# Batch 0's preparation divided among the engines, heads 0 to 7 first

**Profile.** One profiled execution on the slowest core, in us unless ns is written; L12 is line 12 of the kernel. 1 busy time (PEld: TensorE's weight loads), 2 busy tenths in 40 slices (PEclk: granted clock), 3 DMA queues, 4 the chain that ended last, 5 costly groups with the idle time before them and its releaser, 6 DMA issues.

```text
span 2257.3 us, 36088 instructions
## 1 busy us (share of the span) xinstructions
PE 2106.0 (93%) x12938; PEld 1078.4 (48%) x12938; DVE 1744.7 (77%) x2524; ACT 1671.1 (74%) x3241; POOL 960.9 (43%) x1173
## 2 busy tenths in 40 slices
PE   5599955999999999999999999999999999998997
PEld 4489843444444344434434443444444333345886
DVE  7677645888888888988888898889888898726674
ACT  5566644288888888788888878888887887854663
POOL 5767422381482474067236505822661101104441
PEclk9799987799999999999999999999999999999998
DMA  7544413525334335434433544344343434113331
GB/s 257 172 136 150 146 33 85 94 39 128 62 68 105 77 72 117 73 77 100 95 68 64 116 81 79 77 95 85 60 99 62 87 63 113 35 29 102 134 131 48
DMA packets 138178, 209.49 MB, mean 93 GB/s; under 512 B 30671, under 2 KB 95439, under 8 KB 137744
## 3 DMA queue, kind: packets, MB, share of 16 engines
q1 hardware_dynamic: 129936, 189.53, 36.0%
q0 software_dynamic: 7680, 16.87, 2.1%
q10 hardware_dynamic: 384, 0.79, 0.2%
HBM read 129.66 MB, written 72.01 MB: 89 GB/s over the span
## 4 chain that ended last, share of the span: by engine, by line
PE 80%; DVE 11%; ACT 3%; issue 3%; DMA 1%; POOL 1%; ACTq 0%; SPq 0%; POOLq 0%; DVEq 0%
PE PS L1006 20%; PE PS L990 19%; PE PS L973 12%; PE PS L917 6%; DVE NMX L2030 5%; PE PS L948 3%; PE PS L735 3%; PE PS L886 3%; PE PS L887 3%; PE PS L888 3%; PE PS L870 2%; PE PS L872 2%; PE PS L871 2%; PE PS L1013 1%; DVE ST L1585 1%
## 5 line engine op out<-in xcount | busy, mean ns | idle before, releaser
L2030 DVE TENSOR_REDUCE NMX<-PS 128x1 f32<-128x1024 f32 x1024 | 1222.1, 1219 | 242.9 <-PE PS L973 236.8
L1403 ACT ACTIVATE PB<-PS 128x512 f32<-128x512 f32 x2048 | 1098.0, 605 | 209.9 <-PE PS L990 196.2
L990 PE MATMUL PS<-QF,KF 51*128 51x512 f32 x2048 | 792.2, 462 | 6.0 <-ACT SQ L1358 3.0
L973 PE MATMUL PS<-KF,QF 49*128 49x512 f32 x2048 | 706.0, 444 | 19.4 <-DVE NMX L2030 14.1
L990 PEld LDWEIGHTS PS<-QF,KF 51*128 51x128 f32 x2048 | 325.5, 184 | 553.7 <-ACT PB L1403 310.9
L1006 PE MATMUL PS<-PB,V 128*17 128x512 f32 x4096 | 540.5, 600 | 0.2
L973 PEld LDWEIGHTS PS<-KF,QF 49*128 49x128 f32 x2048 | 314.0, 187 | 146.8 <-DVE NMX L2030 88.3
L2361 POOL TENSOR_TENSOR R1R<-R,HI 128x512 fp32r<-128x512 f32 x60 | 76.8, 1280 | 197.5 <-ACT R L1369 197.5
L1793 DVE TENSOR_TENSOR HLR<-HL,HHR 128x512 fp32r<-128x512 f32 x128 | 92.0, 720 | 87.0 <-ACT HHR L1332 80.8
L886 PE MATMUL PS<-W2H,HLR 128*128 128x256 f32 x512 | 143.0, 279 | 0.0
L888 PE MATMUL PS<-W2H,HHR 128*128 128x256 f32 x512 | 141.7, 277 | 0.0
(11 more groups left out here) (313 smaller groups left out, 3068.2 us busy)
## 6 DMA issues: line engine op xcount, KB each, us to landing
W<-in_w SPq DMA_DIRECT2D x32, 1024.0 KB
QF<-qs SPq DMA_DIRECT2D x186, 128.0 KB, 4.6
KF<-qs SPq DMA_DIRECT2D x186, 128.0 KB, 7.3
qs<-HI SPq DMA_DIRECT2D x64, 256.0 KB, 2.2
qs<-R1R SPq DMA_DIRECT2D x64, 256.0 KB, 2.5
PX<-x2d SPq DMA_DIRECT2D x8, 1024.0 KB, 5.7
QX<-x2d SPq DMA_DIRECT2D x8, 1024.0 KB, 5.3
out_x<-QX SPq DMA_DIRECT2D x8, 1024.0 KB, 5.2
```

Of the source, the lines that this page charges most:

```text
L973: m = e.matmul(PS[:, 2 * i + half, :], QF[k][at:at + ROWS_S, p * SEQ + ti * 128:p * SEQ + ti * 128 + 128], KF[k][at:at + ROWS_S, p * SEQ + ...
L990: e.matmul(PS[:, bank, :], KF[k][at:at + ROWS_ST, p * SEQ + sbk * 128:p * SEQ + sbk * 128 + 128], QF[k][at:at + ROWS_ST, p * SEQ + th * 51 ...
L1403: e.activation(PB[j % 3][:, h * 512:(h + 1) * 512], PS[:, place["e", tile], :], ACT.Exp).then_inc(e_out, 1)
L2030: e.tensor_reduce(NMX[:, u % 2, at:at + 1], PS[:, 2 * i:2 * i + 2, :], AX.XY, ALU.max, negate=True).then_inc(s_max, 1)
```

**Timings so far.**

| | before |
|---|---|
| median of 3 executions | 2262.46 us (2256.07 to 2263.05) |
| the profiled execution: its own time, its span | 2259.07 us, 2257.3 us |
| PE busy | 2106.0 us (93%) |
| DVE busy | 1744.7 us (77%) |
| ACT busy | 1671.1 us (74%) |
| POOL busy | 960.9 us (43%) |
| batch 0's x is asked for, first score starts | 306.83 us, 378.81 us |
| PE busy in 340 to 350 us and in 350 to 360 us | 0.00 us and 2.04 us |

**Reference program.**

```python
q, k = rms(q), rms(k)          # g_rms * t * rsqrt(mean(t*t) + eps), by head
q, k = rope(q), rope(k)
scores = jnp.einsum('bhtd,bhsd->bhts', qh, kh) * scale + 1.0
attn = jax.nn.softmax(scores, axis=-1)
y = jnp.einsum('bhts,bhsd->bhtd', attn, vh)
...
x = x + 0.5 * _L0_ffn_ref(_layernorm(x, axis=-1), ...)
x = x + _L0_attn_ref(_layernorm(x, axis=-1), ...)
x = x + 0.5 * _L0_ffn_ref(_layernorm(x, axis=-1), ...)
```

**Patch.** Batch 0 no longer goes through the step tables. Each engine has a function `lead` for it. x comes in two loads. Squares and copies of q and k go to buffers for all eight tiles (QK0, SQ0, in PB's space). VectorE turns, sums, roots and scales heads 0 to 7; then GpSimd does so for heads 8 to 15. HI and LO of the first four pieces have four buffers instead of two; LO is made from PSUM, and the first head pair's rows of QF and KF are copied from HI and LO in SBUF, without DRAM. The other pieces are split at steps 13 to 17 instead of 0 to 4. Batch 1's preparation begins at step 6 instead of 4, its x has a buffer of its own (PX1), and is loaded once batch 0's 16 sums are through. ScalarE writes all six row blocks of ones ahead of step 0. In the last expert of each layer, TensorE does c8 4 to 7 one row group after the other, and VectorE adds each group as it comes.

```diff
-PIECES_0 = ((40, 0, 0), (41, 0, 2), (42, 1, 0), (43, 1, 2), (0, 1, 1), (1, 1, 3), (2, 0, 1), (4, 0, 3))
-
-BEGIN = {1: 4, 2: 55, **{b: BATCH * (b - 1) - EARLY for b in range(3, 8)}}
+PIECES_0 = ((0, 0, 2), (0, 0, 0), (0, 1, 2), (0, 1, 0), (13, 1, 1), (14, 1, 3), (15, 0, 1), (17, 0, 3))
+
+
+BEGIN = {1: 6, 2: 55, **{b: BATCH * (b - 1) - EARLY for b in range(3, 8)}}
 
...
+        QK0 = put("QK0", [128, 8, 512], here=pb_at)
+        SQ0 = put("SQ0", [128, 8, 512], here=pb_at + 4096)
+        T30 = put("T30", [128, 2, 512], here=pb_at + 8192)
+        PX1 = put("PX1", [128, 8, 256], here=pb_at + 4096)
+        HI0 = put("HI0", [128, 2, 512], F32R, here=qf_at + 2048)
+        LO0 = put("LO0", [128, 2, 512], F32R, here=qf_at + 4 * 2048)
 
...
+        def straight(e, k, pc, sem_):
+
+            _, hf, j = PIECES_0[k]
+            dst, pieces_ = (KF[0], PIECE_K) if j == 2 else (QF[0], PIECE_Q)
+            src = lo_of(k) if pc else hi_of(k)
+            for r, which in enumerate(pieces_):
+                if which == pc:
+                    for ab in range(2):
+                        row = 64 * ab + 16 * r
+                        e.dma_start(dst[row:row + 16, hf * 512:(hf + 1) * 512].bitcast(F32),
+                                    src[16 * ab:16 * ab + 16, :].bitcast(F32)).then_inc(sem_, 16)
+
...
             def load_px(b):
-                if b:
-
-                    e.wait_ge(sp_full, 8 * b if b > 1 else 6)
-                e.dma_start(PX[:, :, :], rows(x2_d, b)).then_inc(ld_px, 16)
+                if b > 1:
+                    e.wait_ge(sp_full, 8 * b)
+                else:
+                    e.wait_ge(sq_sum, 16)
+                e.dma_start(px_of(b)[:, :, :], rows(x2_d, b)).then_inc(ld_px, 16)
 
...
+            def lead():
+
+                for h in range(2):
+                    part = slice(4 * h, 4 * h + 4)
+                    e.dma_start(PX[:, part, :], rows(x2_d, 0)[:, part, :]).then_inc(ld_first[0] if h else ld_px, 16)
+                e.wait_ge(set_act, 2)
+                e.wait_ge(sp_raw, 1)
+                straight(e, 0, 0, ld_p0)
+                for k, sem_ in ((0, ld_p0), (1, ld_p0), (2, ld_first[1])):
+                    e.wait_ge(sp_lo[k // 2], k % 2 + 1)
+                    straight(e, k, 1, sem_)
+                for _ in stores(0, 0, 4):
+                    pass
+                straight(e, 3, 1, ld_first[2])
+                for i in range(2):
+                    e.wait_ge(st_q[i], 64)
+                load_pair(e, QF[0], 0, PIECE_Q, 1, ld_u[0])
 
...
-                    for c8 in range(8):
-                        e.wait_ge(h_lo, 8 * X + c8 + 1)
-                        for s in range(CT):
-                            lo, hi = HLR[:, c8, s * 128:(s + 1) * 128], HHR[:, c8, s * 128:(s + 1) * 128]
-                            y = PS[:, 2 + s, 0:D]
-                            e.matmul(y, lo, W2H[k][:, c8, :], start=(c8 == 0), stop=False)
-                            e.matmul(y, hi, W2L[k][:, c8, :], start=False, stop=False)
-                            m = e.matmul(y, hi, W2H[k][:, c8, :], start=False, stop=(c8 == 7))
-                            if c8 == 7:
-                                m.then_inc(l2_full, 1)
+                    order = [(c8, s) for c8 in range(8) for s in range(CT)]
+                    if x == NE - 1:
+
+                        order = order[:16] + [(c8, s) for s in range(CT) for c8 in range(4, 8)]
+                    for c8, s in order:
+                        if s == 0:
+                            e.wait_ge(h_lo, 8 * X + c8 + 1)
+                        lo, hi = HLR[:, c8, s * 128:(s + 1) * 128], HHR[:, c8, s * 128:(s + 1) * 128]
+                        y = PS[:, 2 + s, 0:D]
+                        e.matmul(y, lo, W2H[k][:, c8, :], start=(c8 == 0), stop=False)
+                        e.matmul(y, hi, W2L[k][:, c8, :], start=False, stop=False)
+                        m = e.matmul(y, hi, W2H[k][:, c8, :], start=False, stop=(c8 == 7))
+                        if c8 == 7:
+                            m.then_inc(l2_full, 1)
...
+            def lead():
+
+                banks[:] = RING_LEAD
+                ringed[0] = 0
+                e.wait_ge(ld_px, 16)
+                again(AGAIN[11], V_BANK)
+                for g in range(3):
+                    across(0, g)
+                e.wait_ge(wq_lo, 1)
+                both(0, 0)
+                across(0, 3)
+                for t in range(1, 8):
+                    both(0, t)
+                piece = split(0, 0, 4)
+                next(piece)
+                for k, first, last in ((0, 0, 3), (2, 3, 6)):
+                    for t in range(first, last):
+                        value(0, t)
+                    next(piece)
+                    next(piece, None)
+                for t in range(6, 8):
+                    value(0, t)
+                again(AGAIN[9], V_BANK)
+                for bank in range(4):
+                    take(bank)
+                banks[:] = RING
+                ringed[0] = 0
 
...
+                elif u == 0 and r == 0 and i == 0:
+                    e.wait_ge(ld_first[1], 96)
+                elif u == 0 and r == 4 and i == 0 and half == 0:
+                    e.wait_ge(ld_first[2], 96)
                 elif r == (0 if u else 8) and i == 0 and half == 0:
                     e.wait_ge(ld_u[k], 192 * (u // 3 + 1))
...
-            def ones():
-                for k in range(3):
-                    if k == 1:
-
-                        for i in range(2):
-                            e.wait_ge(st_q[i], 64)
-                        for p in range(2):
-                            load_pair(e, KF[0], D, PIECE_K, p, ld_u[0] if p else ld_p0)
-                    for t in (QF[k], KF[k]):
-                        e.copy(t[32:64, :], ONES[32:64, 0:1].to_broadcast([32, 2048]))
-                        e.copy(t[96:128, :], ONES[96:128, 0:1].to_broadcast([32, 2048])).then_inc(set_act, 1)
-                    yield BATCH - 1
-
-            side.begin(0, ones())
-            prepare(side, 0, 0, pre_x, split, values)
-            for n in range(BATCH):
-                side.run(n)
+            def ones(k):
+                for t in (QF[k], KF[k]):
+                    e.copy(t[32:64, :], ONES[32:64, 0:1].to_broadcast([32, 2048]))
+                    e.copy(t[96:128, :], ONES[96:128, 0:1].to_broadcast([32, 2048])).then_inc(set_act, 1)
+
+            def lead():
+
+                ones(0)
+                for g in range(4):
+                    e.wait_ge(xt_full, g + 1)
+                    e.copy(XTH[:, :, g * 256:(g + 1) * 256],
+                           PS[:, place["xt", g], :].rearrange("p (a n) -> p a n", a=2)).then_inc(xt_raw, 1)
+                for t in range(8):
+                    e.wait_ge(qk_full, t + 1)
+                    e.copy(QK0[:, t, :], PS[:, place["qk", t], :]).then_inc(qk_out, 1)
+                    e.activation(SQ0[:, t, :], PS[:, place["qk", t], :], ACT.Square).then_inc(qk_sq, 1)
+                piece = split(0, 0, 4)
+                next(piece)
+                for t in range(3):
+                    copied_v(0, t)
+                next(piece)
+                next(piece)
+                e.wait_ge(sp_raw, 2)
+                straight(e, 1, 0, ld_p0)
+                next(piece)
+                next(piece, None)
+                e.wait_ge(sp_raw, 4)
+                straight(e, 2, 0, ld_first[1])
+                straight(e, 3, 0, ld_first[2])
+                for t in range(3, 8):
+                    copied_v(0, t)
+
+                for i in range(2):
+                    e.wait_ge(st_q[i], 64)
+                load_pair(e, KF[0], D, PIECE_K, 1, ld_u[0])
+                for part in range(1, 3):
+                    e.wait_ge(ld_first[part], 96)
+                for k in range(1, 3):
+                    ones(k)
+
+            lead()
...
+                    steps = [(f, s) for f in (summed, added) for s in range(CT)]
+                    if x == NE - 1:
+
+                        steps = [(f, s) for s in range(CT) for f in (summed, added)]
+                    for f, s in steps:
+                        f(s)
 
 
...
+            def lead():
+
+                for h in range(2):
+                    part = slice(4 * h, 4 * h + 4)
+                    e.wait_ge(ld_first[0] if h else ld_px, 16)
+                    for i in range(4 * h, 4 * h + 4):
+                        m = e.bn_stats(ST6[:, 0, i, :], PX[:, i, :])
+                    own.out(m)
                     own.wait(e)
-                    for hf in range(2):
-                        e.wait_ge(rq_root, hf + 1)
-                        for i in range(4):
-                            scale(e, 4 * hf + i)
+                    for i in range(4 * h, 4 * h + 4):
+                        m = e.bn_aggr(MV[:, 0, i, :], ST6[:, 0, i, :])
+                    own.out(m)
+                    own.wait(e)
```

(195 more changed lines are left out.)

109 lines of the change are left out of this document (61 added, 48 removed).

**Effect.** Faster: a run takes 1.6% less time than it did.

| | before | after |
|---|---|---|
| median | 2262.24 us (4 runs, 2256.07 to 2263.05) | 2224.05 us (4 runs, 2223.31 to 2229.73) |
| ratio | | 0.9844, 95% interval 0.983 to 0.9858 |
| the profiled execution: its own time, its span | 2259.07 us, 2257.3 us | 2224.64 us, 2222.8 us |
| PE, DVE, ACT, POOL busy | 2106.0, 1744.7, 1671.1, 960.9 us | 2104.8, 1743.5, 1666.9, 962.5 us |

The kernel became 1.6% faster. By the ratio that is 35 us of 2262 us, and the two spans differ by 34.5 us. No engine has less work to speak of: TensorE's busy time went down by 1.2 us, VectorE's by 1.2 us and ScalarE's by 4.2 us. What went away is idle time.

What follows compares the result with a forecast made beforehand. TensorE was taken to mostly wait from batch 0's load to the first score. First score 26 us earlier, less 5 and 3 us given back, leaves 18; 4 us at the end makes 2262 - 22 = 2240 us, range 2226 to 2256 us.

Steps and rivals of the forecast that it cites:

- From the load of x to the first projection: Batch 0's start: split loads, normalizing on VectorE and low parts from PSUM bring the first projection from 325.5 to about 319 us.
- this order at the end alone: Last four row groups: VectorE's and GpSimd's serial steps, taken group by group, take about 4 us less at the kernel's end.
- Half of the heads: First projection to last scale: half the heads halve VectorE's work by tile, 34 us become about 26 us, 8 us less.
- The roots: Within first projection to last scale: 7 us of roots and scales on VectorE, partly woven in.
- From last scale to first score: Direct copy needing about 7 us replaces DRAM store and reload, values and twelve ScalarE issues, 19 us: 12 us less.
- The stall of 5 us at step 13: TensorE wants heads 8 to 15 at about 385 to 393 us; GpSimd ends near 390 us: about 5 us lost.
- VectorE's eight late sums: VectorE's sums given back against the earlier first score: 3 us added.
- The fill after the first score: Steps until the first weight matmul at 442.1 us: 63 us / 20 = 3.1 us a step.
- The way to slower: GpSimd's half takes 90 us, not 45 us, holding TensorE 50 us at step 13: about 2282 us; slower by over 0.3%, 0.06.
- The two stalls: After the first score: about 5 us at step 13 and 3 us for VectorE's eight late sums, given back.

**Why the prediction was right or wrong.**

The direction and the place were right: the kernel took 2224.05 us against 2262.24 us before, ratio 0.9844 (0.983 to 0.9858). The size was too small. The prediction gave 2240 us, a gain of 22 us, with 2226 to 2256 us as its range. The measured median lies 2 us below that range and the time by the ratio, 0.9844 of 2262.24 us, is 2227 us, 1 us inside it; the gain by the ratio is 35 us.

The main cause of the outcome is that batch 0's first score starts 29.4 us earlier, at 349.46 us instead of 378.81 us, and that nothing behind it gives this back. The largest single part is doing only heads 0 to 7 ahead of it: with all 16 heads on VectorE, all else as in the new kernel, the stretch from the first projection (of x to q and k) to VectorE's last scale of them took 35.05 us instead of 23.0 us, the first score came 11.4 us later and the kernel took 2236.69 us. Putting back one part at a time showed 12.0 us for the heads, 6.2 us for the direct copy and 4.0 us twice for the order in the last expert, 26.2 us together. The 5.7 us ahead of the first projection and the 3.3 us behind the first score were read from the two traces and not tried apart.

Step by step:

- **From the load of x to the first projection, 6 us less.** It was 5.7 us less (18.6 to 12.9 us). Right in size. The first of the two loads took 4.68 us on the chain, the one load before 6.15 us; how the rest divides between normalizing on VectorE and the low parts read from PSUM is open. But the load itself was also asked for 3.6 us earlier, since the last expert of the first feed-forward layer goes group by group too. The prediction counted this order at the end alone, for 4 us. It measured 3.6 us at each end, and with the old order put back alone 4.0 us in either layer.
- **Half of the heads, 34 us down to 26 us.** It became 23.0 us, 11.4 us less instead of 8 us. The mechanism was right and the term mis-sized. The prediction took 3.1 us for a tile from mean durations, and 1.8 us for half a tile. By their starts a whole tile takes 2.47 to 2.60 us with GpSimd idle, and in the old kernel 2.86 to 3.23 us for the three tiles beside which GpSimd took a root; half a tile takes 1.40 us, which is 11 us for eight and not 14 us. The records overlap, and there is next to no fixed cost to halving. From 0.60 us between starts at 512 elements and 0.33 us at 256, only 0.06 us is left over for an operation of no elements. The Trainium skill, "VectorE: DVE Perf Modes", section on the TRN2 errata, says that operations from SBUF pay a fixed extra latency each and advises tiles of at least 512 elements. The trace shows a fixed part of 0.06 us between independent neighbours, which does not stand against 256 elements here. A part of the gain was lost at the head of the stretch: VectorE's first sum came 5.4 us after the first projection, at 321.54 us, and in the old kernel 2.8 us after it, at 328.28 us.
- **The roots.** The second root took 8.7 us of the chain in the old kernel (348.70 to 357.38 us), but VectorE had other work beside it and stood idle for 3.21 us. The prediction allowed for the roots loosely, with 7 us for roots and scales together. Moving them to VectorE is not what won: back on GpSimd alone, the stretch grew by 1.0 us, to 24.05 us, and the first score came 0.5 us later.
- **From last scale to first score, 19 us down to 7 us.** It became 10.3 us, 8.7 us less instead of 12 us. No row stood behind the 7 us. What was missed is a new wait: ScalarE issues eight of the copies, 0.5 to 0.8 us each, and its copies of V stood behind them for 5.49 us, with TensorE waiting for those before the first score. With V copied ahead of those issues, the first score came 7.3 us after the last scale, but the second half of K's rows held the next matmuls. With the way through DRAM put back alone this stretch took 16.5 us, so the direct copy is worth 6 us.
- **The stall of 5 us at step 13,** with TensorE waiting for GpSimd's heads 8 to 15. There was none, and this step failed. GpSimd began at 339.32 us instead of 345 us and took 33.8 us for heads 8 to 15, not 45 us: 0.72 us for 256 elements instead of 0.85 us, and 0.24 to 0.32 us for each operation of a root. The prediction's 0.64 us for 128 elements, from which it went to 0.85 us, was the mean of six operations of 0.45 to 0.79 us, and the long ones ran while VectorE worked beside them. GpSimd was done at 373.07 us, and TensorE used it at 390.74 us, 17.7 us later.
- **VectorE's eight late sums, 3 us.** They ran from 343.50 to 346.19 us, while the first score waited for other things until 349.46 us. They cost nothing.
- **The fill after the first score.** It was taken to be as long as before. It was 3.3 us shorter (61.9 to 58.6 us), with ScalarE's blocks of ones out of the chain and a mean granted clock of 0.86 over the first 60 us of steps instead of 0.73. How much either of the two gave was not tried apart.
- **The way to slower,** GpSimd's half at twice the estimate, was far off: it took three quarters of it.

The sums: forecast 26 us to the first score, less 8 us, plus 4 us, makes 22 us. Measured by the traces 3.6 + 5.7 + 11.4 + 8.7 = 29.4 us, plus 3.3 us, less 1.7 us, plus 3.6 us, makes 34.5 us (rounded terms). The two stalls that did not come are 8 us of the 12.5 us between them.

**What to carry to other kernels.**

When a pipeline starts only once its whole input is prepared, prepare first the part that the first steps need, and give the rest to an engine that is idle until they need it; here that was 12 of 34 us, and it cost nothing because the second half was done 18 us before it was asked for. Take the length of back-to-back operations from the distance of their starts, since their recorded durations overlap and also hide how little halving them costs, and do not price an engine by operations that ran beside another engine's. When work is moved onto an engine's DMA queue, look at what else that engine has to do behind the issues, and when a change sits in a loop that runs twice, count it twice.

**What the runs showed of the hardware that was not expected.**

GpSimd and VectorE slow each other. With GpSimd's roots running beside VectorE's turns, one tile of turning and summing took 332.80 - 331.04 = 1.76 us instead of 1.40 us, and a product of 128x128 took 0.41 us instead of 0.28 us. GpSimd's operations of a root took up to 0.61 us there, against 0.24 to 0.32 us with VectorE idle. In the new kernel, where VectorE takes maxima from PSUM beside GpSimd's roots, they took 0.24 to 0.32 us too. Rows of the run with GpSimd's roots:

```profile
327.36 0.61 POOL L2558 TENSOR_TENSOR RT<-RT,RQ 128x64 f32<-128x64 f32 x1
...
328.96 0.55 POOL L2556 TENSOR_TENSOR RT<-RY 128x64 f32<-128x64 f32 x1
...
336.86 0.29 POOL L2556 TENSOR_TENSOR RT<-RY 128x64 f32<-128x64 f32 x1
337.23 0.32 POOL L2558 TENSOR_TENSOR RT<-RT,RQ 128x64 f32<-128x64 f32 x1
```

With the 2.44 us of waiting for the second root, this can account for VectorE's saved root operations in that run. The Trainium skill, "SBUF — State Buffer", section "SBUF: two separate sides", calls the pair of ports that the two share "an exclusive lock, not a bandwidth split"; VectorE's products with two inputs in SBUF are among those that it names, against a GpSimd operation that reads SBUF. The longer rows fit that, without proving it: in this run one of GpSimd's operations became longer by at most 0.29 us (0.61 instead of 0.32 us), about what one of VectorE's short operations takes (0.28 us at 128x128), and they were not longer where VectorE read PSUM.

A DMA issue on ScalarE's queue took 0.44 us in the kernel before and 0.61 us for most of the copies from SBUF to SBUF in the kernel after (0.51 and 0.82 us were seen too), with SyncE issuing beside it.
